# Attention scores on the PE array: from one step of four row tiles to two steps of two row tiles shared by two batches

## The edit

Stages `A` and `B` now handle half a batch each: item `i` is half `i % 2` of batch `i // 2`, so that it has row tiles 0 and 1 or row tiles 2 and 3 and takes two banks. In the table the first half of `A` of batch `t` stands beside the second half of `B` of batch `t - 5`, at 0.10 of the slot; the second half of `A` of batch `t` stands beside the first half of `B` of batch `t - 4`, at 0.50. The reductions and exponentials follow their halves. The gathering and transposing of the maxima (`nm`, `nmT`, `nmTs`) is planned 0.2 to 0.3 slots later, and the scatters of an ordinary portion 2.8 us earlier. The products, their sizes and the number of instructions of each kind stay as they were.

```diff
         for b in range(GB):
             t = o + b
-            at(t + .10, "A", n, b)
-            at(t + .11, "max", n, 2 * b)
-            at(t + .19, "max", n, 2 * b + 1)
+
+            at(t + .10, "A", n, 2 * b)
+            at(t + .12, "max", n, 2 * b)
+            at(t + .51, "A", n, 2 * b + 1)
+            at(t + .53, "max", n, 2 * b + 1)
             if t in LATE_BATCH:
                 times = LATE_BATCH[t]
-                us(end + times[0], "B", n, b)
-                us(end + times[0] + .01, "exp", n, 2 * b)
-                us(end + times[0] + .02, "exp", n, 2 * b + 1)
+                for h in range(2):
+                    us(end + times[0] + .01 * h, "B", n, 2 * b + h)
+                    us(end + times[0] + .01 * h, "exp", n, 2 * b + h)
...
-            at(t + 4 + .50, "B", n, b)
-            at(t + 4 + .50, "exp", n, 2 * b)
-            at(t + 4 + .52, "exp", n, 2 * b + 1)
+            at(t + 4 + .50, "B", n, 2 * b)
+            at(t + 4 + .52, "exp", n, 2 * b)
+            at(t + 5 + .11, "B", n, 2 * b + 1)
+            at(t + 5 + .13, "exp", n, 2 * b + 1)
             at(t + 5 + .80, "PV", n, b)
...
-            at(o + 3 + .43, "nm", n)
-            at(o + 3 + .84, "nmT", n)
-            at(o + 3 + .88, "nmTs", n)
+            at(o + 3 + .70, "nm", n)
+            at(o + 4 + .05, "nmT", n)
+            at(o + 4 + .09, "nmTs", n)
...
-        times = LATE_PORTION.get(p, (s + .8, s + 4.8, s + 11.8, s + 32.6, s + 32.8, s + 25.8, s + 38.9, 7.0))
+        times = LATE_PORTION.get(p, (s + .8, s + 4.8, s + 11.8, s + 32.6, s + 32.8, s + 25.8, s + 36.1, 7.0))
...
-EMPTIES = {"xT": ("xTs", 1), "k": ("k", 1), "q": ("q", 1), "V": ("V", 1), "A": ("max", 4), "nmT": ("nmTs", 1),
-           "B": ("exp", 4), "PV": ("us", 1), "tz": ("norm", 1), "tO": ("oTs", 1), "wo": ("x1", 1), "x2T": ("x2Ts", 1), "router": ("router", 1),
+EMPTIES = {"xT": ("xTs", 1), "k": ("k", 1), "q": ("q", 1), "V": ("V", 1), "A": ("max", 2), "nmT": ("nmTs", 1),
+           "B": ("exp", 2), "PV": ("us", 1), "tz": ("norm", 1), "tO": ("oTs", 1), "wo": ("x1", 1), "x2T": ("x2Ts", 1), "router": ("router", 1),
...
                     taken = bank_of[stage, n, i]
+                    bi, g0 = i // 2, 2 * (i % 2)
                     for c in range(4):
-                        for g, (b, had) in enumerate(taken):
+                        for g, (b, had) in enumerate(taken, g0):
...
                     taken = bank_of[stage, n, i]
-                    for g, (b, had) in enumerate(taken):
+                    bi, g0 = i // 2, 2 * (i % 2)
+                    for g, (b, had) in enumerate(taken, g0):
                         emptied(had)
-                        e.matmul(banks[b][0:LK, :], kT_[n % 3][32 * g:32 * g + 32, LK * i:LK * i + LK],
-                                 qblk_[n % 2][32 * g:32 * g + 32, i, :, :].rearrange("p j q -> p (j q)"), start=True, stop=False,
+                        e.matmul(banks[b][0:LK, :], kT_[n % 3][32 * g:32 * g + 32, LK * bi:LK * bi + LK],
+                                 qblk_[n % 2][32 * g:32 * g + 32, bi, :, :].rearrange("p j q -> p (j q)"), start=True, stop=False,
                                  skip_group_check=True)
```

More of the change, by code:

```diff
@@ L285, in bank_table @@
         if stage in freed_by:
-            by_half = stage in ("max", "exp")
-            had = (freed_by[stage], n, i // 2 if by_half else i)
+            had = (freed_by[stage], n, i)
             for g, (b, _) in enumerate(table.get(had, [])):
-                if not by_half or g // 2 == i % 2:
-                    pool(had[0]).append((b, had + (g,)))
+                pool(had[0]).append((b, had + (g,)))
     return table
@@ L726, in _ @@
                     for g in (2 * (i % 2), 2 * (i % 2) + 1):
-                        bi = bank_of["B", n, i // 2][g][0]
+                        bi = bank_of["B", n, i][g % 2][0]
                         u = 4 * t + g
@@ L800, in _ @@
                     for g in (2 * (i % 2), 2 * (i % 2) + 1):
-                        bk = banks[bank_of["A", n, i // 2][g][0]]
+                        bk = banks[bank_of["A", n, i][g % 2][0]]
                         e.wait_ge(m_A, 4 * t + g + 1)
@@ L1130, in _ @@
                 elif stage == "B":
-                    for g in range(4):
-                        u = 4 * t + g
+                    for u in (16 * n + 2 * i, 16 * n + 2 * i + 1):
                         pv = prob[u % NP][0:LK, :].rearrange("p (j q) -> p j q", j=4)
@@ L1184, in emptied @@
                 elif stage == "A":
-                    e.wait_ge(v_mx, 4 * t + g + 1)
+                    e.wait_ge(v_mx, 16 * n + 2 * i + g + 1)
                 elif stage == "nmT":
@@ L1188, in emptied @@
                 elif stage == "B":
-                    e.wait_ge(a_ex, 4 * t + g + 1)
+                    e.wait_ge(a_ex, 16 * n + 2 * i + g + 1)
                 elif stage == "PV":
@@ L1259, in _ @@
                 elif stage == "A":
-                    if t == 0:
+                    if n == 0 and i == 0:
                         e.wait_ge(v_msk, 3)
@@ L1270, in _ @@
                                      causb[32 * g:32 * g + 32, c, :],
-                                     mrow_[n % 2][32 * g:32 * g + 32, i, c, :].unsqueeze(1).to_broadcast([32, 4, KB]),
+                                     mrow_[n % 2][32 * g:32 * g + 32, bi, c, :].unsqueeze(1).to_broadcast([32, 4, KB]),
                                      start=(c == 0), stop=False, skip_group_check=True)
@@ L1274, in _ @@
                     e.wait_ge(a_Q, n + 1)
-                    for g, (b, _) in enumerate(taken):
-                        e.matmul(banks[b][:, 0:480], qT_[n % 2][32 * g:32 * g + 32, 128 * i:128 * i + 128],
-                                 kblk_[n % 2][32 * g:32 * g + 32, i, :, :].rearrange("p j k -> p (j k)"), start=False, stop=True,
+                    for g, (b, _) in enumerate(taken, g0):
+                        e.matmul(banks[b][:, 0:480], qT_[n % 2][32 * g:32 * g + 32, 128 * bi:128 * bi + 128],
+                                 kblk_[n % 2][32 * g:32 * g + 32, bi, :, :].rearrange("p j k -> p (j k)"), start=False, stop=True,
                                  skip_group_check=True).then_inc(m_A, 1)
@@ L1288, in _ @@
                     taken = bank_of[stage, n, i]
-                    for g, (b, had) in enumerate(taken):
+                    bi, g0 = i // 2, 2 * (i % 2)
+                    for g, (b, had) in enumerate(taken, g0):
                         emptied(had)
-                        e.matmul(banks[b][0:LK, :], kT_[n % 3][32 * g:32 * g + 32, LK * i:LK * i + LK],
-                                 qblk_[n % 2][32 * g:32 * g + 32, i, :, :].rearrange("p j q -> p (j q)"), start=True, stop=False,
+                        e.matmul(banks[b][0:LK, :], kT_[n % 3][32 * g:32 * g + 32, LK * bi:LK * bi + LK],
+                                 qblk_[n % 2][32 * g:32 * g + 32, bi, :, :].rearrange("p j q -> p (j q)"), start=True, stop=False,
                                  skip_group_check=True)
                     e.wait_ge(v_nT, n + 1)
-                    for g, (b, _) in enumerate(taken):
-                        e.matmul(banks[b][0:LK, :], selb[32 * g:32 * g + 32, i, :],
+                    for g, (b, _) in enumerate(taken, g0):
+                        e.matmul(banks[b][0:LK, :], selb[32 * g:32 * g + 32, bi, :],
                                  nmT_[n % 2][32 * g:32 * g + 32, :, :].rearrange("p j q -> p (j q)"), start=False, stop=True,
```

## The computation

```python
# per batch b of 64: x (128, 128), ctx (120, 128), 16 heads of 8
xn = layernorm(x)
Q, K, V = xn @ wq.T + bq, ctx @ wk.T + bk, ctx @ wv.T + bv
scores = Qh @ Kh.T / sqrt(8)                  # causal mask and key padding mask to -inf
x1 = x + (softmax(scores) @ Vh) @ wo.T + bo
# 8 experts, top 2 by sigmoid(layernorm(x1) @ gate_w + bias), and one shared expert
ffn = 0.1 * shared(h) + sum over 2 experts of 0.1 * w_e * (gelu(h @ up_w[e] + up_b[e]) @ down_w[e] + down_b[e])
out = x1 + ffn / (max(abs(ffn)) + 1e-6)       # h = layernorm(x1)
```

## Where the time went without the edit

| | before |
|---|---|
| median of 3 runs | 893.0 us (890.43 to 893.1) |
| profiled execution: time, span | 893.03 us, 891.3 us |
| granted TensorE clock, mean share of full speed | 0.966 |
| busy PE (matmul), PEld (weight load) | 808.4 us (91%), 550.2 us (62%) |
| busy DVE, ACT, POOL | 649.1 us (73%), 652.3 us (73%), 555.4 us (62%) |
| chain that ended last, by engine | PE 61%, issue 10%, DVE 9%, POOL 8%, ACT 8% |

### Its profile

The page is one execution under the profiler, slowest core; times in us unless marked ns, Lnnn a source line. Parts: engine busy times, 40 slices in busy tenths (PEclk is TensorE's granted clock), DMA queues, the critical chain, the costliest instruction groups (busy, mean ns, idle before and its releaser), DMA issues.

```text
span 891.3 us, 21771 instructions
## 1 busy us (share of the span) xinstructions
PE 808.4 (91%) x7005; PEld 550.2 (62%) x7005; DVE 649.1 (73%) x1767; ACT 652.3 (73%) x1185; POOL 555.4 (62%) x647
## 2 busy tenths in 40 slices
PE   3799999999999999999877459999999999999994
PEld 1345555555555555554555348888888888888673
DVE  6656668778687777757675546777878777777697
ACT  3468887877778777876696539888888888889530
POOL 7267565787878788776566723156565666667531
PEclk9899999989999999999998869999999999999998
DMA  4533543352222222211001134567776778881973
GB/s 117 165 119 107 176 142 120 101 164 65 63 76 74 63 75 85 65 60 48 29 27 51 55 114 181 183 236 264 235 265 238 262 265 284 300 283 43 264 212 106
DMA packets 101382, 128.84 MB, mean 145 GB/s; under 512 B 21143, under 2 KB 81367, under 8 KB 95255
## 3 DMA queue, kind: packets, MB, share of 16 engines
q1 hardware_dynamic: 92183, 108.04, 38.0%
q0 software_dynamic: 9088, 19.42, 6.2%
HBM read 78.79 MB, written 40.56 MB: 134 GB/s over the span
## 4 chain that ended last, share of the span: by engine, by line
PE 61%; issue 10%; DVE 9%; POOL 8%; ACT 8%; another core or an unknown queue 3%; SPq 0%; DMA 0%; ACTq 0%; DVEq 0%; POOLq 0%
PE bank L1291 8%; PE bank L1276 6%; POOL y_scratch L1157 5%; ACT prob L734 5%; PE bank L1373 4%; PE bank L1371 4%; PE bank L1372 4%; PE bank L1382 4%; PE bank L1383 4%; PE bank L1384 4%; PE bank L1296 3%; PE bank L1308 3%; PE bank L1269 3%; PE bank L1251 2%
## 5 line engine op out<-in xcount | busy, mean ns | idle before, releaser
L1157 POOL DMA_INDIRECT y_scratch<-yo,ti x156 | 156.1, 1001 | 123.3 <-DVE yo L1067 87.4
L734 ACT ACTIVATE prob<-bank,padb,sc 120x512 f32<-120x512 f32 x256 | 178.1, 776 | 74.6 <-PE bank L1296 71.1
L1135 POOL TENSOR_SCALAR_AFFINE_SELECT prob<-prob 120x512 f32<-120x512 f32 x256 | 161.4, 634 | 83.2 <-ACT prob L734 77.6
L804 DVE TENSOR_REDUCE nm<-bank 128x4 f32<-128x480 f32 x256 | 150.2, 648 | 63.4 <-PE bank L1276 63.4
L1046 DVE TENSOR_TENSOR gl<-gf,gh 128x512 fp32r<-128x512 f32 x220 | 153.3, 699 | 58.0 <-ACT gh L780 51.6
L1150 POOL DMA_INDIRECT xs_scratch<-x2r,idx x128 | 126.9, 992 | 47.8 <-issue 33.0
L780 ACT ACTIVATE gh<-gf 128x512 fp32r<-128x512 f32 x220 | 138.5, 629 | 5.1
L1291 PE MATMUL bank<-qblk,kT 32*120 32x512 f32 x512 | 113.4, 647 | 0.1
L775 ACT ACTIVATE gf<-bank,wt 128x512 f32<-128x512 f32 x156 | 105.8, 678 | 0.4 <-DVE gl L1046 0.2
L775 ACT ACTIVATE gf<-bank,shb 128x512 f32<-128x512 f32 x64 | 43.6, 682 | 46.0 <-remote 22.3
L1308 PE MATMUL bank<-prob,vm 120*32 120x128 f32 x2048 | 71.1, 279 | 1.3 <-issue 0.7
(11 more groups left out here) (194 smaller groups left out, 1666.4 us busy)
## 6 DMA issues: line engine op xcount, KB each, us to landing
wt<-w_scratch SPq DMA_DIRECT2D x39, 1032.0 KB
xt<-xs_scratch SPq DMA_DIRECT2D x39, 280.0 KB
w_scratch<-x2t SPq DMA_DIRECT2D x8, 1024.0 KB
wt<-y_scratch SPq DMA_DIRECT2D x28, 256.0 KB, 4.8
xs_scratch<-padc SPq DMA_DIRECT2D x15, 280.0 KB, 3.9
x<-in_x SPq DMA_DIRECT2D x16, 256.0 KB, 3.1
qblk<-qT SPq DMA_DIRECT2D x64, 64.0 KB
x_scratch<-x SPq DMA_DIRECT2D x16, 256.0 KB, 2.4
```

Source lines behind the costliest of these rows:

```text
L734: e.activation(prob[u % NP][0:LK, :], banks[bi][0:LK, :], ACT.Exp, scale=sc[0:LK, 0:1], bias=padb[0:LK, t:t + 1]).then_inc(a_ex, 1)
L804: e.tensor_reduce(nm[:, g, i // 2, :], bk[:, 0:480].rearrange("p (j k) -> p j k", j=4), AX.X, ALU.max, negate=True).then_inc(v_mx, 1)
L1135: e.affine_select(out=pv, in_=pv, compare_op=ALU.is_ge, fill=0.0, base=0, pattern=[[0, 4], [1, 128]], channel_multiplier=-1).then_inc(p_cu ...
L1157: e.indirect_dma_start(y_dram, bass.IndirectOffsetOnAxis(ap=ti_[r % NWS][:, c:c + 1], axis=0), yo_[r % NYO][:, c, :], None).then_inc(d_y[r ...
```

## On the chip

The edit cost 6.6% of the run time.

The changed kernel takes 953.73 us (947.75 to 962.8, 10 runs) against 893.55 us of the kernel before beside it: a ratio of 1.066, interval 1.0631 to 1.0689. That is some 59 us slower, where 20 us less was forecast.

The account below looks back on a forecast made before the run. The prediction took TensorE to bound the attention stretch, up to about 450 us. About 0.42 x 60 = 25 us gained, less some 5 us lost at maxima and expert switch, made 20 us: 873 us, likely 857 to 889 us.

Parts of the forecast that it names:

- TensorE sets the pace, others have room: Attention stretch, up to about 450 us: TensorE busy 48.5 of 50 us at full clock, DVE, ACT and POOL 38 to 41.
- 6.2 to 6.3 us a batch instead of 6.67: Attention batches, with ACT and POOL at 5.4 us and chains between them: about 0.42 x 60 = 25 us gained.
- DVE and ScalarE free banks side by side, so up to 0.66 us a batch go: Stage B's fp32 products: stretch from banks freed one by one should go, 0.66 x 64 = 42 us at most.
- 0.78 us (0.66 and 0.12): Per batch: B's stretch of 0.66 us and A's idle before its mask products of 0.12 us (8 us in all) go.
- 5 us lost at the group's maxima and in the switch to the experts: TensorE waits for later group maxima, and the switch to the expert tiles: some 5 us off the 25 us gain.
- The rival: Second step: A's mask products queue behind B's maxima products, halves run in turn; 0.2 us a batch, 906 us; slower: chance 0.11.

## Review

### Why the prediction was wrong

The prediction gave 873 us (857 to 889); the kernel took 953.7 us, 6.6% more than the kernel before instead of 2.3% less.

**The main cause.** After the change TensorE needs banks that DVE's reductions free at two points of each slot, where it needed them at one, and the other work of DVE's in-order queue was left in lumps that were placed for one long gap. Every eight batches a lump of 6.8 us (layernorm statistics and routing, 257.6 to 264.5 us) stood between the reductions of two neighbouring halves. It is the 4.4 us of work of the kernel before and some 2.5 us by which single DVE operations grew, one of them beside an addition of GpSimd. Every four batches the group's maxima came late, every eighth batch behind the second routing stage. Between batches 32 and 56 TensorE waited for these two 14.6 us (0.8 us before), up to 2.8 us at a time, and within each wait of 2.8 us its granted clock fell to half for 10.2 to 13.7 us (34.1 us of the 195.6 us, none before). Moving routing and maxima in the table, without touching one instruction, brought the kernel from 953.7 to 927.7 us; with two stages of the ScalarE moved as well, to 923.2 us. Putting the halves back side by side brought 903.9 us, 0.8% above the kernel before.

**TensorE sets the pace, others have room: the step that failed.** The prediction read that DVE was busy for 37.84 of 50 us and took the rest as slack. That share was right and said nothing about where the slack lies. DVE's four reductions of a batch ran as one block of 2.35 us, so its other work had a gap of 4.1 to 5.2 us in one piece; after the change the block is two of 1.2 us, and the same idle time is in two gaps, too short for a lump of 4.4 us, let alone one of 6.8. The trace before showed the lump (244.16 to 248.54 us, where the reductions start 0.15 us after its last operation does), and it showed the price: stage B's fp32 products behind it took 3.08 instead of 1.51 us and the batch 7.5 instead of 6.4 us. Neither was looked at. That DVE's amount of work isn't the point was measured: with reductions over half of the keys the changed kernel gained some 12 us and the kernel before some 9 us, and in the changed kernel the lump and the interval over it stayed (7.3 us and 12.2 to 12.8 us).

**6.2 to 6.3 us a batch instead of 6.67: the term that missed.** Between batches 32 and 56 a batch took 6.6 us before and 8.2 us after.

**DVE and ScalarE free banks side by side, so up to 0.66 us a batch go.** Right in kind where nothing stands in the way. But 0.66 us is a mean over unlike batches. Of the 30 between 200 and 400 us in the kernel before, stage B's fp32 products took 1.4 to 1.8 us in 22, and 2.0 to 3.1 us in the other 8. Three of these, at 248, 301 and 354 us, took 3.07 us or more behind the lump of layernorm statistics and routing. That part, some 0.15 us a batch, was the same fault that the change made larger, and it was priced as a gain. An undisturbed batch of the changed kernel shows what the pairing does (timeline of TensorE):

```profile
280.01 0.34 PE L1270 MATMUL bank<-mrow,causb 32*128 32x120 bf16 x6
280.15 0.69 PE L1293 MATMUL bank<-qblk,kT 32*120 32x512 f32 x2
280.19 0.21 PE L1270 MATMUL bank<-mrow,causb 32*128 32x120 bf16 x2
280.25 0.62 PE L1277 MATMUL bank<-kblk,qT 32*128 32x480 f32 x2
280.68 0.59 PE L1293 MATMUL bank<-qblk,kT 32*120 32x512 f32 x2
280.71 0.56 PE L1277 MATMUL bank<-kblk,qT 32*128 32x480 f32 x2
281.10 0.38 PE L1298 MATMUL bank<-nmT,selb 32*120 32x512 bf16 x2
```

The products of two batches start 0.1 us apart and end together, 1.47 us for the step; the next step, in which the other kind starts first (282.86 and 282.88 us), takes 1.34 us, 2.81 us in all, against 1.47 + 1.72 = 3.19 us for the two steps before the change (259.89 to 261.36 and 256.38 to 258.11 us). That is 0.4 us a batch where 0.78 us (0.66 and 0.12) were priced, and in the first batches, before routing begins, it shows: batches 9 and 10 follow after 5.5 and 5.7 us instead of 6.4.

**5 us lost at the group's maxima and in the switch to the experts.** Mis-sized. TensorE's wait for the maxima went from 5.1 to 15.2 us between 20 and 450 us. The last three batches, with places of their own in the table, took 30.5 instead of 22.0 us, and they took 29 to 31 us in the kernels with routing, maxima, normalizing or the addition moved too.

**The rival: masks of A queue behind B's maxima products and the halves run one after the other, 906 us.** It named the right side and the wrong mechanism, and its size was a fifth of what was measured (13 of some 59 us); the steps above ran beside each other, with either kind first.

**The clock.** The prediction counted TensorE's busy share at full clock and gave new waits no price beyond their own length. Between 250 and 300 us of the kernel before the granted clock was 1.00, and TensorE's longest wait was 0.4 us. In the changed kernel it fell to 0.50 within each of the three waits of 2.8 us between batches 32 and 56. So 16.7 us more of idle time in these batches came with up to 14.8 us of time lost at half clock. In the kernel with all three moves TensorE was idle for 14.6 us of that stretch, 1.4 us at most in one wait, and only 3.4 us were at half clock.

**What stays open.** With the halves put back side by side the kernel still took 0.8% more than before, and of the 29 us that the kernel with all three moves lacks, the last three batches hold 8.6 us (30.6 instead of 22.0). The rest is not settled: between batches 32 and 56 its chain runs over the ScalarE's normalizing (9% of it), and DVE still holds 11 us there, where it held none before. No order was found that makes the paired steps faster than the kernel before.

### What to carry to other kernels

A share of busy time says how much slack an engine has, not in what pieces (here DVE was busy for 38 of 50 us, and one lump of 6.8 us made TensorE wait 2.8 us). Before one block of work is split in two, list what its in-order queues hold between the blocks: the longest lump must fit the shorter gaps, or it has to be moved or cut as well. Curing one lump can only show the next: the routing moved alone gave 8 us, with the maxima 24 us. And price a new wait of TensorE together with the slow stretch that can follow it, here 10 us or more at half clock with a wait of 2.8 us.

### What the runs showed of the hardware

A DVE operation that takes 0.17 us alone took 1.94 us beside GpSimd's addition of 1.27 us, and 2.20 us at most. The Trainium skill says in "SBUF — State Buffer", section "SBUF: two separate sides", that a pair of ports is shared between GpSimd and DVE operations of certain modes or with two inputs in SBUF, and that the one that starts first holds it for its whole length. The trace agrees as far as a stall goes, and not on the order: DVE's operation is recorded as starting first, at 258.94 us against 258.98, and ends at 260.88, 0.63 us after the addition (starts on GpSimd are rough). With the addition moved away this operation took 0.71 us at most and the lump around it was shorter by 2.3 us, yet the kernel took 954.83 us.

Row tiles of different batches, operands and types ran beside one another as well as four tiles of one stage did, bf16 masks on two of them and fp32 scores on the other two.
